# A selective-scan kernel: one TensorE task moved by one slot, one ScalarE task by four

## The chip, the cores and the metric

The kernel runs on one core of one Trainium2 chip. The metric is the device time of one execution in microseconds (us). The profile shows TensorE as PE (its weight loads as PEld), VectorE as DVE, ScalarE as ACT, GpSimd as POOL and SyncE, which issues most transfers, as SP.

## The reference

The input is x of 4 batches, 1024 tokens and 256 channels. The program computes

```
x = x + 0.5 * ffn(layernorm(x))
x = x + mamba(layernorm(x))
x = x + 0.5 * ffn(layernorm(x))
```

The change is inside mamba, whose core is, for 512 inner channels e and 16 states n:

```
xn    = rmsnorm(layernorm(x));  skip = xn @ skip_w.T;  x = xn @ in_w.T
x     = silu(causal_conv4(x))
delta = softplus((x @ wd1.T) @ wd2.T + wd2_b)         # wd1: 64 rows
B, C  = x @ wB.T, x @ wC.T                            # 16 values each per token
h[t]  = exp(delta[t] * A) * h[t-1] + delta[t] * x[t] * B[t]
y[t]  = sum over n of h[t] * C[t]
out   = resid + ((y + D * x) * silu(skip)) @ out_w.T
```

## The kernel before, in words

`mamba` splits the 4 x 1024 tokens into 8 segments of 512 (`i` = 0 to 7; two halves of a batch follow each other, and an odd segment takes over the state of the even one before it). A segment is worked through in 32 units `K` (`UNITS`), 16 states for the inner channels 0 to 255 and then 16 for 256 to 511. Each unit holds two blocks `j` of 128 channels x 512 tokens. So a unit is one state of 256 channels. In it

- ACT computes `exp(delta*A)` into `a_bank[K % 2]`, two instructions (`decay`, L970). Since there are two such banks, `decay(K)` waits until DVE has finished with unit K-2. In even segments ACT also saves the last column of the state (`keep_carry(K-2)`, L982), before `decay(K)`.
- POOL computes `delta*x*B` (`drive`, L1174).
- DVE runs the recurrence, two scans (`scan`, L1303), and for 10 of 16 states multiplies by C itself (`weigh`, L1315, into `hc`, a ring of 3). For the other 6 (states 0, 2, 5, 7, 10, 12) the scan goes to `hid` and POOL multiplies by C (L1186, into `hc_pool`).
- PE adds the products up in `y_bank` by an identity matrix (`add_up`, L1480): unit K-1 in slot K where DVE weighed it, unit K-3 where POOL did.

Beside this, each segment prepares the next: its projections, convolution and step sizes are pieces of work given to fixed slots `k` = 0 to 31 by two dictionaries, `PLACES` for PE and `AT` for the other engines. Every engine runs its program in order: in slot k of the loop ACT emits `decay(K)`, then `prepare` (`accumulate`, `silu`, `project`, `step_size`, `softplus`), then `gate_half` (the tanh of the gate), then `turn` (`standardise` into `xn_tok`, `take_turned`, `standardise` of x_tok). PE emits `feed_through` (D*x, the start of a new sum in `y_bank`, L1468, in slots 2 and 18), then the `add_up`s, then the planned work of the slot.

The work that matters here, with its slots:

- ACT, slot 17: four `silu`s (L1055, L1051), with a table load ahead of them and one behind them.
- DVE, slot 17: `finish` (L1325) reads the sum of the first 16 units out of `y_bank`. `feed_through` waits for it.
- PE, slot 17: `xproj` (L1448), four matmuls of the `x` just made. The result is read by ACT's `project` in slot 20 (L1063), which gives `proj`: the input of `dt` and, through a DMA of SP, the B and C rows of the next segment.
- PE, slots 20 to 23: `dt` 0 to 3 (L1452), each read by ACT's `step_size` in slots 22 to 25 (L1068). Two banks alternate, so `dt` 2 waits for `step_size` 0 and `dt` 3 for `step_size` 1.
- ACT, slot 25: after `step_size` 3 the two `softplus`es (L1075), with a table load ahead, and one behind them for the next `decay`.
- ACT, slots 21 and 22: `standardise` into `xn_tok` (L992) for the segment after next, two instructions per slot. PE transposes the result in slots 27 and 28 (L1431). This work exists in segments 0 to 5 only; the preparation of a next segment exists in segments 0 to 6.

Of the kernel before, what the change touches and what calls it, by code (L numbers as in the profile page):

```python
# [718 lines left out]
def mamba(nc, mem, bc_rows):  # L719
# [27 lines left out]
        "out": ((6, 6), (7, 7)),  # L747
        "skip": ((9, 9), (10, 10), (24, 24), (25, 25)),
        "taps": ((), (), (12, 12, 13, 13), (13, 13, 14, 14)),
        "xproj": ((17, 17),),  # L750
        "dt": ((20,), (21,), (22,), (23,)),
        "turn": ((27,), (28,)),
    }
# [8 lines left out]
        "proj": (20,),  # L762
        "step": (22, 23, 24, 25),
        "softplus": (25,),
        "xn_tok": (21, 22),
        "xn": (29, 30),
        "z": (30, 31),
        "conv": (2, 3),
# [72 lines left out]
    with ExitStack() as ctx:  # L841
# [39 lines left out]
        xn_tok = tmp_u[:, 0:2, :].rearrange("p a (b d) -> p (a b) d", d=DIM)  # L881
# [615 lines left out]
def build(nc, x_in, w256_in, w512_in, w128_in, w64_in, out):  # L1497
    with ExitStack() as ctx:
        sb = lambda n, s, d=F32: ctx.enter_context(nc.sbuf_tensor(n, s, d))
        mem = {  # L1500
            "x_tok": sb("x_tok", [P, TILES, DIM]),
            "w256": sb("w256", [P, KD, W256_COLS]),
            "w512": sb("w512", [P, KE, W512_COLS]),
            "w128": sb("w128", [P, W128_COLS]),
            "w64": sb("w64", [RANK, W64_COLS]),
            "ident": sb("ident", [P, P]),
            "eps": sb("eps", [P, 1]),
            "moments": sb("moments", [P, TILES, 2]),
            "late": sb("late", [P, 4, 2, BANK]),
            "coef": sb("coef", [P, 2, 12, BT]),  # L1510
        }
        load_sem = {n: ctx.enter_context(nc.semaphore(f"load_{n}")) for n in (
            "x", "x0", "x1", "x2", "x3", "weights", "late_weights", "ident")}
        ins = {
            "x": x_in.rearrange("b (t p) d -> p (b t) d", p=P),
            "w256": w256_in.rearrange("(k p) f -> p k f", p=P),
            "w512": w512_in.rearrange("(k p) f -> p k f", p=P),
            "w128": w128_in, "w64": w64_in,
        }
        setup(nc, mem, load_sem, ins)  # L1520
        ffn(nc, mem, "f1", load_sem, None, measured=(), leave_late=True)
        mamba(nc, mem, nc.dram_tensor("bc_rows", [2, 2 * STATE, BANK], F32, kind="Internal").ap())
        ffn(nc, mem, "f2", None, out.rearrange("b (t p) d -> p (b t) d", p=P), measured=(0, 1),
            leave_late=False)
# [34 lines left out]
```

## Time and profile before

| | |
|---|---|
| median of 3 runs | 1292.46 us (1291.24 to 1292.56) |
| profiled execution | 1291.24 us, span of its instructions 1289.5 us |
| PE busy | 1085.8 us, 84% of the span |
| DVE busy | 1160.1 us, 90% |
| ACT busy | 762.3 us, 59% |
| POOL busy | 852.9 us, 66% |
| granted TensorE clock, mean | 0.962 of 2.4 GHz |

The two ffn parts take the first 190 us and the last 180 us about; DVE's first scan starts at 223.1 us and the last at 1094.4 us. Busy shares are means over these stages. In the timeline views "start us, us, engine line op out<-in xcount" stand in this order, and in brackets the idle time ahead of the instruction with what ended it. A matmul of fp32 appears as two records, so the two matmuls of one `add_up` are "x4". Neighbouring records overlap by up to 0.1 us in these rows, so the distance between two starts is the better measure of what one costs.

### The profile page before, as it was taken

Reading aid. Unit: us, or ns where it says so; the run is one execution under the profiler, and the core shown is the slowest. Engines: PE = TensorE matmul, PEld = TensorE weight load, DVE = VectorE, ACT = ScalarE, POOL = GpSimd, SP = SyncE. Lnnn points to the kernel's source line nnn. Section 1 sums busy time; section 2 is a strip of 40 time slices with the busy share of each in tenths; the row PEclk is TensorE's granted clock in tenths of the full one; section 3 lists DMA queues with packets and bytes.
Section 4 is the critical chain, followed back from the end, with each engine's and each line's share of the span. In section 5 each row is a group of like instructions: output and inputs, shape, how many; then the busy total and the mean of one; then the engine's idle time right before and its main releaser. Section 6 shows DMA issues by size and latency. Waiting matters only on the chain. (4 is left out here: it accounts for less than half of the span.)

```text
span 1289.5 us, 11061 instructions
## 1 busy us (share of the span) xinstructions
PE 1085.8 (84%) x2800; PEld 476.4 (37%) x2800; DVE 1160.1 (90%) x1727; ACT 762.3 (59%) x1298; POOL 852.9 (66%) x374
## 2 busy tenths in 40 slices
PE   3999747689799889979989988998996977899974
PEld 2444213234343344335334434433532523444421
DVE  3765899999999999999999999999999999675587
ACT  2656658748546756854764784575575443366665
POOL 0000002989999999999999999999999998000000
PEclk9999988789999999999999999999999988899997
DMA  6000002345344545444454444544444442000003
GB/s 212 1 1 0 1 1 97 117 155 172 132 161 134 178 132 181 158 137 164 141 163 156 163 143 153 163 165 146 155 158 163 163 163 82 1 1 1 1 1 131
DMA packets 48000, 146.57 MB, mean 114 GB/s; under 512 B 5504, under 2 KB 14336, under 8 KB 47936
## 3 DMA queue, kind: packets, MB, share of 16 engines
q1 hardware_dynamic: 47440, 145.03, 33.6%
q10 hardware_dynamic: 496, 0.82, 0.2%
q8 instruction: 23, 0.38, 0.1%
q14 instruction: 41, 0.34, 0.1%
HBM read 141.05 MB, written 4.72 MB: 113 GB/s over the span
## 5 line engine op out<-in xcount | busy, mean ns | idle before, releaser
L1174 POOL TENSOR_TENSOR late<-m_dx,m_brow 128x1024 f32<-128x1024 f32 x256 | 596.5, 2354 | 4.5 <-DVE m_a_bank L1303 4.3
L970 ACT ACTIVATE m_a_bank<-m_delta,m_negA 128x512 f32<-128x512 f32 x512 | 335.1, 683 | 178.8 <-DVE m_hc L1315 139.3
L1480 PE MATMUL m_y_bank<-m_hc,ident 128*128 128x512 f32 x640 | 324.5, 632 | 84.6 <-DVE m_hc L1315 84.4
L1186 POOL TENSOR_TENSOR m_hc_pool<-m_hid,m_crow 128x1024 f32<-128x1024 f32 x96 | 225.7, 2351 | 16.2 <-DVE m_hid L1303 15.9
L1480 PEld LDWEIGHTS m_y_bank<-m_hc,ident 128*128 128x128 f32 x640 | 119.5, 197 | 263.5 <-DVE m_hc L1315 148.5
L1315 DVE TENSOR_TENSOR m_hc<-m_a_bank,m_crow 128x512 f32<-128x512 f32 x320 | 203.8, 681 | 0.0
L1303 DVE TENSOR_TENSOR_SCAN m_a_bank<-m_a_bank,m_carry,late 128x512 f32<-128x512 f32 x160 | 196.8, 1280 | 0.0
L1303 DVE TENSOR_TENSOR_SCAN m_a_bank<-m_a_bank,late 128x512 f32<-128x512 f32 x160 | 186.5, 1212 | 0.0
L1480 PE MATMUL m_y_bank<-m_hc_pool,ident 128*128 128x512 f32 x384 | 183.9, 602 | 0.3 <-POOL m_hc_pool L1186 0.3
L1195 POOL TENSOR_TENSOR m_dx<-m_delta,m_x 128x1024 f32<-128x1024 f32 x16 | 37.7, 2357 | 216.3 <-ACT m_delta L1075 216.3
L1303 DVE TENSOR_TENSOR_SCAN m_hid<-m_a_bank,m_carry,late 128x512 f32<-128x512 f32 x96 | 118.0, 1275 | 0.0
L1303 DVE TENSOR_TENSOR_SCAN m_hid<-m_a_bank,late 128x512 f32<-128x512 f32 x96 | 112.0, 1210 | 6.1 <-ACT m_a_bank L970 6.1
L1437 PE MATMUL m_w_bank<-m_xn,w 128*128 128x512 f32 x240 | 112.5, 596 | 2.6 <-DVE m_dx L1355 2.6
L1480 PEld LDWEIGHTS m_y_bank<-m_hc_pool,ident 128*128 128x128 f32 x384 | 73.4, 194 | 91.7 <-issue 88.6
L432 PE MATMUL f_pair<-f_h,w 128*128 128x512 f32 x192 | 93.1, 613 | 7.7 <-ACT f_h L549 7.7
L982 ACT ACTIVATE m_carry<-m_a_bank 128x2 f32<-128x2 f32 x80 | 13.5, 169 | 110.3 <-DVE m_hc L1315 110.1
L1437 PEld LDWEIGHTS m_w_bank<-m_xn,w 128*128 128x128 f32 x240 | 44.9, 190 | 62.8 <-issue 53.2
L481 PE MATMUL f_pair<-f_z,w 128*128 128x512 f32 x128 | 65.4, 592 | 0.0
L549 ACT ACTIVATE f_h<-f_a,w 128x512 f32<-128x512 f32 x96 | 63.6, 712 | 1.0 <-DVE f_a L271 1.0
L1457 PE MATMUL m_w_bank<-w,m_gate 128*128 128x256 f32 x256 | 57.8, 379 | 1.5 <-DVE m_gate L1325 1.5
L256 DVE TENSOR_SCALAR f_cpl<-f_cpl,f_slope,f_base 128x512 f32<-128x512 f32 x32 | 17.4, 543 | 42.2 <-ACT f_cpl L581 42.1
L432 PEld LDWEIGHTS f_pair<-f_h,w 128*128 128x128 f32 x192 | 34.2, 191 | 56.9 <-issue 38.9
(156 smaller groups left out, 1302.7 us busy)
## 6 DMA issues: line engine op xcount, KB each, us to landing
m_brow<-bc_rows SPq DMA_DIRECT2D x128, 512.0 KB, 4.9
m_crow<-bc_rows SPq DMA_DIRECT2D x128, 512.0 KB, 4.0
x_tok<-x_in SPq DMA_DIRECT2D x4, 1024.0 KB, 8.4
out<-x_tok SPq DMA_DIRECT2D x3, 1024.0 KB, 4.4
w<-w_in SPq DMA_DIRECT2D x1, 1024.0 KB, 11.7
out<-x_tok SPq DMA_DIRECT2D x4, 256.0 KB, 2.1
w<-w_in SPq DMA_DIRECT2D x1, 750.0 KB, 10.4
w<-w_in ACTq DMA_DIRECT2D x1, 512.0 KB, 5.7
```

The source lines that it names most:

```text
L432: last = nc.tensor.matmul(pair[2][:, h, :], w(w256, W256, "w2", k), h1[:, k, half(h)], start=k == 0, stop=k == KD - 1)
L481: last = nc.tensor.matmul(out[:, m, :], second, z[:, b % 2, 1, half(n)], start=False, stop=True)
L549: nc.scalar.activation(h1[:, m, half(h)], source, ACT.Gelu, bias=w128[:, o:o + 1]).then_inc(h1_ready, 1)
L970: nc.scalar.activation(a_bank[K % 2][:, j, :], delta[:, i % 2, c, :], ACT.Exp, scale=negA[:, c, n:n + 1]).then_inc(S["a"], 1)
L1174: nc.gpsimd.tensor_tensor(u[:, K % U_RING, :, :], dx[:, i % 2, 2 * q:2 * q + 2, :], brow[:, K // 2 % ROW_RING, K % 2, :].unsqueeze(1).to_b ...
L1186: nc.gpsimd.tensor_tensor(hc_pool[:, before % POOL_RING, :, :], hid[:, before % POOL_RING, :, :], crow[:, K // 2 % ROW_RING, K % 2, :].uns ...
L1195: nc.gpsimd.tensor_tensor(dx[:, p % 2, cs], delta[:, p % 2, cs], x[:, p % 2, cs], ALU.mult)\
L1303: nc.vector.tensor_tensor_scan(hid[:, pool_before(K) % POOL_RING, j, :] if by_pool(K) else a, a, u[:, K % U_RING, j, :], 0.0 if i % 2 == 0 ...
L1315: nc.vector.tensor_tensor(hc[:, before % HC_RING, j, :], a_bank[K % 2][:, j, :], crow[:, K // 2 % ROW_RING, K % 2, :], ALU.mult).then_inc( ...
L1437: op = nc.tensor.matmul(b, w256[:, part, o:o + P], xn[:, (p if kind == "in" else i) % 2, part, :], start=part == 0, stop=part == KD - 1)
L1457: op = nc.tensor.matmul(b[:, part * DIM:(part + 1) * DIM], gate[:, d, at:at + P], col("out", d, DIM), start=d == 0, stop=d == KE - 1)
L1480: op = nc.tensor.matmul(y_bank[:, j, :], ident[:, :], source[:, before % ring, j, :], start=False, stop=K % PASS == PASS - 1)
```

## The change

Two entries of the slot tables differ. `xproj` is emitted by PE in slot 18 instead of 17, hence behind `feed_through` and `add_up(17)` of that slot instead of ahead of them. The `standardise`s into `xn_tok` are emitted by ACT in slots 25 and 26 instead of 21 and 22, hence in slot 25 between the `softplus`es and `decay(26)`, and in slot 26 between `gate_half` 2 and `decay(27)`. No instruction is added or removed, and no buffer changes.

```
--- before.py
+++ after.py
@@ -747,7 +747,7 @@
         "out": ((6, 6), (7, 7)),
         "skip": ((9, 9), (10, 10), (24, 24), (25, 25)),
         "taps": ((), (), (12, 12, 13, 13), (13, 13, 14, 14)),
-        "xproj": ((17, 17),),
+        "xproj": ((18, 18),),
         "dt": ((20,), (21,), (22,), (23,)),
         "turn": ((27,), (28,)),
     }
@@ -762,7 +762,7 @@
         "proj": (20,),
         "step": (22, 23, 24, 25),
         "softplus": (25,),
-        "xn_tok": (21, 22),
+        "xn_tok": (25, 26),
         "xn": (29, 30),
         "z": (30, 31),
         "conv": (2, 3),
```

## Rows read from the trace of the kernel before

**Rows 1.** Busy time by stretch: us, then PE, PEld, DVE, ACT, POOL, clock, DMA

```profile
333.00:443.00 110.00, 98.95 (x243) 43.81 (x241) 109.93 (x127) 65.65 (x105) 106.65 (x47) 0.99 0.45 154
```

**Rows 2.** DVE's waits from 223 to 1108 us: total, times, longest

```profile
DVE m_hid L1303 <- ACT m_a_bank L970: 6.1, 8, 1.0
```

**Rows 3.** Timeline of DVE in segment 2: finish, unit 24, unit 26

```profile
509.76 1.28 DVE L1325 SCALAR_TENSOR_TENSOR m_gate<-m_y_bank,m_gate 128x512 f32<-128x512 f32 x2
...
528.68 2.32 DVE L1303 TENSOR_TENSOR_SCAN m_a_bank<-m_a_bank,late 128x512 f32<-128x512 f32 x2
...
536.57 2.34 DVE L1303 TENSOR_TENSOR_SCAN m_hid<-m_a_bank,late 128x512 f32<-128x512 f32 x2 [0.96 <-ACT m_a_bank L970]
```

**Rows 4.** Timeline of PE in segment 2, slots 17 to 22

```profile
508.88 3.67 PE L1448 MATMUL m_w_bank<-m_x,w 128*96 128x512 f32 x8
512.39 1.88 PE L1468 MATMUL m_y_bank<-m_x,m_diag_d 128*128 128x512 f32 x4
514.10 1.88 PE L1480 MATMUL m_y_bank<-m_hc,ident 128*128 128x512 f32 x4
...
524.55 1.98 PE L1452 MATMUL m_w_bank<-m_proj,w 64*128 64x512 f32 x4
```

**Rows 5.** Timeline of ACT in segment 2, slots 21 to 26

```profile
518.98 1.08 ACT L992 ACTIVATE m_tmp_u<-x_tok,m_shift_n,m_scale_n 128x256 f32<-128x256 f32 x2
...
525.71 0.69 ACT L1068 ACTIVATE m_delta<-m_w_bank,w 128x512 f32<-128x512 f32 x1 [0.17 <-PE m_w_bank L1452]
...
526.82 1.30 ACT L970 ACTIVATE m_a_bank<-m_delta,m_negA 128x512 f32<-128x512 f32 x2
...
530.34 0.67 ACT L1068 ACTIVATE m_delta<-m_w_bank,w 128x512 f32<-128x512 f32 x1
...
535.75 1.30 ACT L970 ACTIVATE m_a_bank<-m_delta,m_negA 128x512 f32<-128x512 f32 x2
```

**Rows 6.** Timeline of DVE in segment 1: finish, unit 26

```profile
402.30 1.29 DVE L1325 SCALAR_TENSOR_TENSOR m_gate<-m_y_bank,m_gate 128x512 f32<-128x512 f32 x2
...
428.29 2.46 DVE L1303 TENSOR_TENSOR_SCAN m_hid<-m_a_bank,m_carry,late 128x512 f32<-128x512 f32 x2
```

**Rows 7.** Timeline of PE in segment 1: xproj, dt 1 and 2

```profile
400.32 3.67 PE L1448 MATMUL m_w_bank<-m_x,w 128*96 128x512 f32 x8 [0.54 <-ACT m_x L1051]
...
416.72 1.98 PE L1452 MATMUL m_w_bank<-m_proj,w 64*128 64x512 f32 x4
```

**Rows 8.** Timeline of ACT in segment 1: step_size 1 and 3, decay(26)

```profile
417.88 0.69 ACT L1068 ACTIVATE m_delta<-m_w_bank,w 128x512 f32<-128x512 f32 x1 [1.32 <-PE m_w_bank L1452]
...
422.06 0.69 ACT L1068 ACTIVATE m_delta<-m_w_bank,w 128x512 f32<-128x512 f32 x1
...
427.38 1.30 ACT L970 ACTIVATE m_a_bank<-m_delta,m_negA 128x512 f32<-128x512 f32 x2
```

**Rows 9.** Timeline of PE: the feed_through of slot 2 in segment 2

```profile
455.39 1.98 PE L1468 MATMUL m_y_bank<-m_x,m_diag_d 128*128 128x512 f32 x4 [1.44 <-DVE m_gate L1325]
```

**Rows 10.** ACT's groups by line: table loads ahead of the prologue's table_of

```profile
L1007 ACT ACT_TABLE_LOAD x2 | 2.6, 1283 | 0.0
```

**Rows 11.** Timeline of DVE in segment 6, unit 26

```profile
972.21 2.34 DVE L1303 TENSOR_TENSOR_SCAN m_hid<-m_a_bank,late 128x512 f32<-128x512 f32 x2 [0.96 <-ACT m_a_bank L970]
```

**Rows 12.** Timeline of PE: add_ups behind long waits

```profile
272.62 3.78 PE L1480 MATMUL m_y_bank<-m_hc,ident 128*128 128x512 f32 x4 [6.32 <-DVE m_hc L1315]
...
542.98 3.47 PE L1480 MATMUL m_y_bank<-m_hc,ident 128*128 128x512 f32 x4 [2.43 <-DVE m_hc L1315]
...
760.79 2.83 PE L1480 MATMUL m_y_bank<-m_hc,ident 128*128 128x512 f32 x4 [2.43 <-DVE m_hc L1315]
...
978.61 1.98 PE L1480 MATMUL m_y_bank<-m_hc,ident 128*128 128x512 f32 x4 [2.86 <-DVE m_hc L1315]
```

**Rows 13.** Busy time by stretch, columns as in rows 1: around 542.98

```profile
542.00:548.00 6.00, 5.02 (x11) 2.47 (x12) 6.00 (x8) 4.34 (x10) 6.00 (x3) 0.72 0.41 139
508.00:530.00 22.00, 21.41 (x47) 7.85 (x46) 21.36 (x25) 18.31 (x36) 21.39 (x10) 1.00 0.47 158
```

More of the change, by code:

```diff
@@ L749, in mamba @@
         "taps": ((), (), (12, 12, 13, 13), (13, 13, 14, 14)),
-        "xproj": ((17, 17),),
+        "xproj": ((18, 18),),
         "dt": ((20,), (21,), (22,), (23,)),
@@ L764, in mamba @@
         "softplus": (25,),
-        "xn_tok": (21, 22),
+        "xn_tok": (25, 26),
         "xn": (29, 30),
```

## The prediction

> **What bounds the kernel now.** I read the busy time by stretch first. In a stretch of 110 us that is nearly all of segment 1 DVE is busy for 109.93, with POOL close behind at 106.65 [rows 1]. Then DVE's waits: in the 885 us of that stage its scans wait for ACT for 6.1 us in 8 places, never over 1.0, and never for POOL [rows 2]. So DVE sets the pace, and what the change does to the time is what it does to DVE's waits. There is no other work of DVE's that could be drawn forward into a wait, as it runs in order. Then the timelines of DVE, PE and ACT around slots 17 to 26, since the moved tasks stand there. In even segments DVE waits in unit 26 (0.96 us in segment 2, [rows 3]) for `decay(26)`, which stands behind the softpluses. In odd segments it does not wait, but only just: `decay(26)` starts at 427.38 and the scan at 428.29 [rows 6, 8], a distance of 0.91, where the even segment, in which the scan did wait, has 536.57 - 535.75 = 0.82 [rows 3, 5]. The odd margin is thus 0.09 us.
>
> **Part one, the standardise pair in slot 25.** Its two instructions take 1.08 us as a record, 0.98 in distance of starts once the 0.1 of overlap is off [rows 5]. They leave slot 21, where ACT has time to spare, and come to stand between softplus and `decay(26)`, where nothing covers them: in even segments scan(26) waits already, so 0.98 us is added; in odd ones 0.98 - 0.09 = 0.89. The pair of slot 26 stands behind `decay(26)` and the tanh. `decay(27)` then starts 1.24 + 0.5 + 0.98 + 0.25 = 2.97 us after `decay(26)` (an estimate: a decay pair, whose record is 1.30 [rows 5], a tanh, the standardise pair and the carry), and its first half is there 0.82 later, at 3.8. DVE starts scan(27) 0.82 + 2.25 (the scans of unit 26, 2.34 as a record [rows 3]) + 0.6 (one gate instruction) = 3.7 us after `decay(26)`. So it costs 0.1 at most, taken as nothing. Does the Identity of `standardise` behind softplus need a table load? In the prologue `step_size`, also Identity, follows the Softplus load of `table_of` and has no load of its own (the two loads of L1007 [rows 10], one of them for Softplus, are all there is ahead of it). So none.
>
> Does leaving slots 21 and 22 give something back? Segment 6 has no `standardise` at all in these slots, and its scan(26) waits the same 0.96 us [rows 11]. So ACT's work there is not in the chain that ends in `decay(26)`: nothing is given back.
>
> **Part two, xproj behind feed_through.** Before, PE uses the time in which DVE runs unit 17 and `finish` for xproj: in segment 2 it starts at 508.88, feed_through follows at 512.39, add_up(17) at 514.10 [rows 4]. Afterwards feed_through comes first, and it waits for `finish`, as it does in slot 2 already [rows 9]. `finish` starts at 509.76 and its record is 1.28 us long [rows 3], so PE stands until about 511.1, 2.2 us more than the 508.88 of before. From there: feed_through 1.8, add_up(17) 1.7, xproj 3.5 at most (3.4 without the wait for its input), all from distances of starts in [rows 4]. xproj starts at 514.6 instead of 508.88 and ends at 518.1. The next task, add_up(16), thus starts 2.25 later than before. What is behind it in PE's queue, in order: add_up(16), add_up(19), dt 0, add_up(20), add_up(18), dt 1, dt 2, add_up(22), dt 3. PE is 97% busy in this stretch (21.41 of 22 us, [rows 13]), so only its short waits for DVE absorb something: dt 1 comes 1.8 late, at 526.3 instead of 524.55 [rows 4].
>
> What ACT does about it: `project` in slot 20 stands until 518.1 and still lets `decay(21)` through in time (an estimate: ready at 519.9, wanted at 520.8). `step_size` 1 now waits for dt 1 and starts 1.8 late, at 527.5 instead of 525.71. `decay(24)` behind it starts 0.84 later, at 528.35 instead of 526.82 [rows 5]; its first half is there at 529.2, and scan(24), at 528.68 before [rows 3], waits 0.5. From `decay(24)` on ACT runs without a pause (2.1 us to `decay(25)`, 1.24 to `step_size` 3), so `step_size` 3 starts at 531.7 instead of 530.34: 1.35 late. softplus and its loads keep that. With part one `decay(26)` comes 1.35 + 0.98 = 2.3 late, and so does scan(26), the 0.5 at unit 24 included. Even segment: 2.3 us; segment 6, which has no standardise, 1.35.
>
> Odd segment: `finish` starts at 402.30 [rows 6], feed_through at 403.65, xproj at 407.2 instead of 400.32 [rows 7]. The same steps give dt 1 at 418.9 instead of 416.72, `step_size` 1 at 420.05 instead of 417.88, scan(24) just in time, and dt 3 done at 423.9, hence `step_size` 3 at 423.95 instead of 422.06 [rows 7, 8]: 1.9 late. With 0.98 and less the margin of 0.09, scan(26) comes 2.8 late.
>
> Sum without the clock: segments 0, 2, 4 at 2.3 (6.9), segment 6 at 1.35, segments 1, 3, 5 at 2.8 (8.4): 16.65 us. Nothing gives it back, as DVE has no idle time elsewhere to shrink. POOL gains slack from it. SP sees `proj` 3.5 us later, but its transfer of the rows stands about ten units behind in its queue. The ring `hc` needs add_up(19) by unit 24: also far off.
>
> **The granted clock.** PE now gets a new pause ahead of feed_through: in segment 2 from 508.88 at the latest to 511.1, 2.2 us; in segment 1, where xproj had itself waited 0.54 [rows 7], from 399.8 to 403.65, 3.9 us. The trace shows what pauses can do: behind idle times of 6.32, 2.43 and 2.43 us an add_up took 3.78, 3.47 and 2.83 us where it takes 1.98, and behind 2.86 us it took 1.98 [rows 12]. The granted clock around the second is 0.72 as a mean of 1.0 (2.4 GHz) and 0.5 (1.2 GHz) [rows 13]. A fall costs 0.85 to 1.8 us of PE, 1.4 as a mean of the three. In slots 18 to 24 PE's lateness goes on to DVE one for one, as worked out. The three odd pauses are longer than the 2.86 that passed without a fall, so I take a fall in each, and one in the four even pauses of 2.2: 4 x 1.4 = 5.6 us. Bounds: none (0), and all seven at 1.8 (12.6).
>
> The Trainium skill, TensorE: Matmul & The Clock Gate, section on HAM oscillation, tells of kernels whose waits between bursts of matmuls put the engine back to half clock before each burst. By that rule every new pause would cost; the trace agrees for three of the four rows of [rows 12] and disagrees for the second longest pause.
>
> The sum is 1291.24 (the profiled execution's own time, 1.7 above its span) + 16.65 + 5.6 = 1313.5 us. This execution was the fastest of three, 1.2 below the median, so a median might lie up to 1 higher; I leave it at 1313.
>
> **The rivals.** *No fall of the clock*: the same mechanism at 1291.2 + 16.65 = 1307.9. For it: pauses of 2.86 us pass without one. *A fall in each pause*, which is what the skill's rule would say: 7 x 1.4 = 9.8, 1317.7; against it the same row. *xproj is absorbed*: PE catches up before dt 1, and only the standardise pair costs: 3 x 0.98 + 3 x 0.89 = 5.6, 1296.8. It would need PE to idle 1.8 us between slots 18 and 21, and it idles 0.6 in all of 22 us [rows 13]. *Faster*: ACT's own load is what delays `decay(26)`, so that 2.16 us less in slots 21 and 22 and 0.98 more in slot 25 net 1.2 us and remove the waits in unit 26 of the four even segments, 0.96 each [rows 3, 11]: 3.8, giving 1287.4. It decides if `step_size` 1 no longer waits for PE; against it, segment 6 and the waits for PE of 0.17 and 1.32 in [rows 5, 8]. *No difference*: only if the moved tasks ended before what they delay, 1291.
>
> **How the numbers follow.** Forecast with three to five falls 0.45; none to two falls 0.21; six or seven 0.14; xproj absorbed 0.10; dearer than all this 0.04; faster 0.03; no difference 0.03. The first three are one mechanism. Its low end is the sum without falls and with 0.4 less in each of 7 segments, 1305; its high end 1291.2 + 16.65 + 12.6 = 1320.5. Drawn a little towards the absorbed case the range is 1302 to 1320. Within 0.2% (2.6 us) nothing can be told from no change. Faster 0.03, same 0.04, slower 0.93.
>
> **What would show it.** The page after: DVE's total wait for ACT's L970 rises from 6.1 to about 28, with one wait near 1.8 to 2.8 in unit 26 of segments 0 to 5 and one near 0.5 or more in unit 24 of even ones. PE waits on L1325 ahead of L1468 in slot 18 in segments 0 to 6, about 2.2 and 3.9 us. `step_size` 1 waits about 2 us for PE. Odd segments become longer by 2.8 to 4.2, segment 7 by nothing. L992 has no table load. I am wrong if PE is found idle between xproj and dt 1, if scan(26) waits for less than 0.9 more, or if half-clock stretches do not stand behind the new pauses.

## The result: 1.84% slower, and the profile after

The changed kernel takes 1316.64 us (median of 4 runs, 1315.49 to 1318.98) against 1292.51 us before (4 runs): a ratio of 1.0184, 95% interval 1.0167 to 1.0202. The profiled execution took 1316.35 us with a span of 1314.6 us, 25.1 more than before. The forecast was 1313.0, in a range of 1302 to 1320.

Busy times have hardly moved (DVE 1162.0 us for 1160.1, ACT 760.6 for 762.3), so nearly all of this is waiting. First the waits of DVE over the scan stage, as in [rows 2]:

```profile
DVE m_hid L1303 <- ACT m_a_bank L970: 23.9, 15, 2.8
DVE m_a_bank L1303 <- ACT m_a_bank L970: 6.4, 7, 1.2
```

Together 30.3 us instead of 6.1: 24.2 us more of waits of the scans for ACT's `decay`. They are not simply 24.2 of the 25.1. DVE's first scan starts at 223.92 us instead of 223.07, and its last `finish` at 1125.93 instead of 1098.93. The kernel before:

```profile
1098.93 1.29 DVE L1325 SCALAR_TENSOR_TENSOR m_gate<-m_y_bank,m_gate 128x512 f32<-128x512 f32 x2 [2.08 <-PE m_y_bank L1480]
```

The changed kernel:

```profile
1125.93 1.29 DVE L1325 SCALAR_TENSOR_TENSOR m_gate<-m_y_bank,m_gate 128x512 f32<-128x512 f32 x2 [2.08 <-PE m_y_bank L1480]
```

So the scan stage has grown from 875.9 to 902.0 us, by 26.1: 24.2 of waits, and about 2.0 in which DVE counts as busy. These 2.0 are spread as 0.3 over each of segments 0 to 5 and 0.1 over segment 6. In part they follow from the waits, as an instruction behind a wait does not overlap by 0.1 with the one ahead of it. The stage began 0.9 later, and what follows it was 1.9 shorter (188.7 us for 190.6), which no wait of the scans explains: over all eleven profiled executions of this document the end takes 188.6 to 188.9 us in five and 190.1 to 190.6 in six.

Where the waits stand is seen in DVE's timeline, here every scan of segment 2 and of segment 1 that waited (compare [rows 3] and [rows 6]):

```profile
417.50 2.46 DVE L1303 TENSOR_TENSOR_SCAN m_hid<-m_a_bank,m_carry,late 128x512 f32<-128x512 f32 x2 [0.77 <-ACT m_a_bank L970]
...
426.77 2.47 DVE L1303 TENSOR_TENSOR_SCAN m_a_bank<-m_a_bank,m_carry,late 128x512 f32<-128x512 f32 x2 [0.91 <-ACT m_a_bank L970]
...
436.31 2.46 DVE L1303 TENSOR_TENSOR_SCAN m_hid<-m_a_bank,m_carry,late 128x512 f32<-128x512 f32 x2 [2.35 <-ACT m_a_bank L970]
...
519.71 2.34 DVE L1303 TENSOR_TENSOR_SCAN m_hid<-m_a_bank,late 128x512 f32<-128x512 f32 x2 [0.64 <-ACT m_a_bank L970]
...
529.55 2.34 DVE L1303 TENSOR_TENSOR_SCAN m_hid<-m_a_bank,late 128x512 f32<-128x512 f32 x2 [0.67 <-ACT m_a_bank L970]
...
538.79 2.35 DVE L1303 TENSOR_TENSOR_SCAN m_a_bank<-m_a_bank,late 128x512 f32<-128x512 f32 x2 [1.24 <-ACT m_a_bank L970]
...
548.54 2.34 DVE L1303 TENSOR_TENSOR_SCAN m_hid<-m_a_bank,late 128x512 f32<-128x512 f32 x2 [2.81 <-ACT m_a_bank L970]
```

These are units 21, 24 and 26 of segment 1, and units 18, 21, 24 and 26 of segment 2. Before, segment 1 had no wait at all, and segment 2 those of unit 18 (0.64) and unit 26 (0.96, [rows 3]). Why ACT is late there is in the queues of PE and ACT. PE in segment 2, slots 18 to 20 (compare [rows 4]):

```profile
519.12 2.41 PE L1468 MATMUL m_y_bank<-m_x,m_diag_d 128*128 128x512 f32 x4 [2.37 <-DVE m_gate L1325]
521.32 3.19 PE L1480 MATMUL m_y_bank<-m_hc,ident 128*128 128x512 f32 x4
524.35 3.60 PE L1448 MATMUL m_w_bank<-m_x,w 128*96 128x512 f32 x8
527.78 1.88 PE L1480 MATMUL m_y_bank<-m_hc_pool,ident 128*128 128x512 f32 x4
```

feed_through waits 2.37 us for `finish`; then it and add_up(17) take 5.23 us (519.12 to 524.35) where they took 3.5 before; only then comes xproj, and add_up(16) behind it starts 8.66 us after feed_through. ACT in the same segment, slots 20 to 26 (compare [rows 5]):

```profile
527.98 0.59 ACT L1063 ACTIVATE m_proj<-m_w_bank 96x512 f32<-96x512 f32 x1 [4.31 <-PE m_w_bank L1448]
...
537.15 0.69 ACT L1068 ACTIVATE m_delta<-m_w_bank,w 128x512 f32<-128x512 f32 x1 [2.51 <-PE m_w_bank L1452]
...
543.31 2.00 ACT L1075 ACTIVATE m_delta<-m_delta 128x1024 f32<-128x1024 f32 x2
545.22 1.08 ACT L992 ACTIVATE m_tmp_u<-x_tok,m_shift_n,m_scale_n 128x256 f32<-128x256 f32 x2
546.20 0.15 ACT L982 ACTIVATE m_carry<-m_a_bank 128x2 f32<-128x2 f32 x1
546.43 1.28 ACT L970 ACT_TABLE_LOAD   x1
547.72 1.30 ACT L970 ACTIVATE m_a_bank<-m_delta,m_negA 128x512 f32<-128x512 f32 x2
```

`project` stands for 4.31 us and `step_size` 1 for 2.51 instead of 0.17. Behind softplus come the two `standardise`s, 545.22 to 546.20, without a table load of their own. The clock over three of the new pauses (columns as in [rows 1]):

```profile
403.00:411.00 8.00, 4.14 (x7) 1.60 (x6) 8.00 (x10) 6.73 (x10) 7.88 (x4) 0.81 0.61 202
518.00:524.00 6.00, 4.88 (x8) 2.11 (x9) 5.36 (x6) 5.07 (x9) 5.38 (x3) 0.72 0.58 175
...
859.00:867.00 8.00, 7.50 (x11) 3.17 (x12) 8.00 (x9) 2.92 (x5) 7.87 (x5) 0.61 0.45 149
```

In each the granted clock was at its lower level, 1.2 GHz, for a part of the stretch.

### The profile page after: what moved, and what is told of

Its sections match the earlier page's. It is cut to its first block and busy times, and to the rows that moved or that the text cites. A ratio compares the mean times of both kernels' runs of the same rounds, so it can differ in the third digit from the quotient of the medians.

```text
span 1314.6 us, 11061 instructions
## 1 busy us (share of the span) xinstructions
PE 1090.7 (83%) x2800; PEld 479.5 (36%) x2800; DVE 1162.0 (88%) x1727; ACT 760.6 (58%) x1298; POOL 853.1 (65%) x374
## 5 line engine op out<-in xcount | busy, mean ns | idle before, releaser
L970 ACT ACTIVATE m_a_bank<-m_delta,m_negA 128x512 f32<-128x512 f32 x512 | 334.5, 683 | 165.8 <-DVE m_hc L1315 127.3
L1186 POOL TENSOR_TENSOR m_hc_pool<-m_hid,m_crow 128x1024 f32<-128x1024 f32 x96 | 225.7, 2351 | 25.1 <-DVE m_hid L1303 24.7
L1468 PE MATMUL m_y_bank<-m_x,m_diag_d 128*128 128x512 f32 x64 | 41.2, 777 | 39.6 <-DVE m_gate L1325 39.6
```

The costliest lines, as they stand in the source:

```text
L970: nc.scalar.activation(a_bank[K % 2][:, j, :], delta[:, i % 2, c, :], ACT.Exp, scale=negA[:, c, n:n + 1]).then_inc(S["a"], 1)
L1186: nc.gpsimd.tensor_tensor(hc_pool[:, before % POOL_RING, :, :], hid[:, before % POOL_RING, :, :], crow[:, K // 2 % ROW_RING, K % 2, :].uns ...
L1468: nc.tensor.matmul(y_bank[:, j, :], diag_d[:, 2 * q + j, :], x[:, i % 2, 2 * q + j, :], start=True, stop=False)
```

## The experiments

Nine runs follow, each set with runs of the kernel before on the same chip; ratios are to that kernel, with a 95% interval. The waits are those of all scans for ACT's L970, and the table lists by segment how much more of them there is than before (worked out from the brackets in DVE's timelines of one profiled execution of each):

| kernel | seg 0 | 1 | 2 | 3 | 4 | 5 | 6 | sum |
|---|---|---|---|---|---|---|---|---|
| full change | 2.4 | 4.0 | 3.8 | 3.9 | 3.7 | 5.2 | 1.2 | 24.2 |
| xproj_only | 1.3 | 3.9 | 1.2 | 3.1 | 1.2 | 2.9 | 1.2 | 14.7 |
| xn_tok_only | 1.1 | 0.8 | 1.0 | 0.8 | 1.0 | 0.8 | 0.0 | 5.4 |
| pause_filled | 2.5 | 2.5 | 2.2 | 2.5 | 2.2 | 2.5 | 1.2 | 15.6 |
| xproj_ahead_of_add | 2.6 | 4.1 | 2.2 | 4.8 | 2.2 | 4.8 | 1.2 | 21.9 |

**xproj_only**

```
-        "xproj": ((17, 17),),
+        "xproj": ((18, 18),),
```

> xproj in slot 18, xn_tok left in slots 21 and 22. Theory (two parts that add up: the standardise pair costs its own 0.98 us ahead of decay(26) in segments 0 to 5, xproj the rest of 24.1): 24.1 - 5.9 = 18.2 us over before, ratio 1.014; DVE waits in units 21 and 24 as in the full change, in unit 26 0.98 less each. Rival A (the standardise pair is what delays; xproj only fills waits that are there anyway): ratio 1.000 to 1.003. Rival B (the pair is hidden once PE is late): ratio 1.018, as the full change.

Measured: ratio 1.0123 (1.0107 to 1.0138), 1309.31 us. That excludes both rivals, and also the theory's 1.014, by a little. The reason is in the trace. In segments 2 and 4 PE's pause was again 2.37 us, but the feed_through behind it was not slowed, unlike in the full change:

```profile
518.37 1.98 PE L1468 MATMUL m_y_bank<-m_x,m_diag_d 128*128 128x512 f32 x4 [2.37 <-DVE m_gate L1325]
```

So two falls of the clock are missing, and unit 21 waits only in the odd segments. The even segments show xproj's part without a fall, 1.2 to 1.3 us each; the odd ones, with a fall each, 2.9 to 3.9.

What one fall costs can be read from the distance between the starts of feed_through and xproj. In segment 0 of the full change, where no fall came, it is 298.17 - 294.63 = 3.54 us; in segments 1 and 5 it is 5.24 and 6.39:

```profile
294.63 1.98 PE L1468 MATMUL m_y_bank<-m_x,m_diag_d 128*128 128x512 f32 x4 [1.38 <-DVE m_gate L1325]
...
298.17 3.60 PE L1448 MATMUL m_w_bank<-m_x,w 128*96 128x512 f32 x8
...
407.33 3.26 PE L1468 MATMUL m_y_bank<-m_x,m_diag_d 128*128 128x512 f32 x4 [3.86 <-DVE m_gate L1325]
...
412.57 3.60 PE L1448 MATMUL m_w_bank<-m_x,w 128*96 128x512 f32 x8
...
859.50 3.78 PE L1468 MATMUL m_y_bank<-m_x,m_diag_d 128*128 128x512 f32 x4 [3.86 <-DVE m_gate L1325]
...
865.89 3.60 PE L1448 MATMUL m_w_bank<-m_x,w 128*96 128x512 f32 x8
```

Put beside the added waits of the same segment, PE's loss comes out of DVE's waits one for one in the odd segments:

| kernel, segment | feed_through to xproj | over 3.54 | added waits | waits less that |
|---|---|---|---|---|
| full change, 1 | 5.24 | 1.70 | 4.03 | 2.33 |
| full change, 3 | 5.05 | 1.51 | 3.85 | 2.34 |
| full change, 5 | 6.39 | 2.85 | 5.20 | 2.35 |
| xproj_only, 1 | 6.06 | 2.52 | 3.89 | 1.37 |
| xproj_only, 3 | 5.24 | 1.70 | 3.06 | 1.36 |
| xproj_only, 5 | 5.09 | 1.55 | 2.91 | 1.36 |

What is left is the same each time, 2.3 us for both moves and 1.4 for xproj alone, and the difference is the 0.98 of the standardise pair. A fall cost 1.5 to 2.9 us here.

**xn_tok_only**

```
-        "xn_tok": (21, 22),
+        "xn_tok": (25, 26),
```

> xn_tok in slots 25 and 26, xproj left in slot 17. Theory: 3 x 0.98 + 3 x 0.89 = 5.6 us over before, ratio 1.0043, all of it in DVE's wait at unit 26 of segments 0 to 5, segment 6 unchanged at 0.96. Rival A (the pair is the larger part): ratio over 1.009. Rival C (ACT's relief in slots 21 and 22 pays part of it back): ratio 1.000 to 1.002.

Measured: ratio 1.0031 (1.0019 to 1.0044), about 4 us. The wait grew by 5.4 us in the profile. The theory's 1.0043 lies in the interval, rival A does not; rival C's upper end, 1.002, just touches it, but the trace decides against it, as no wait became shorter and segment 6, which has no `standardise`, kept its 0.96. The even case:

```profile
542.36 2.34 DVE L1303 TENSOR_TENSOR_SCAN m_hid<-m_a_bank,late 128x512 f32<-128x512 f32 x2 [1.94 <-ACT m_a_bank L970]
```

1.94 less 0.96 is 0.98, the pair's length to the hundredth. In odd segments it is 0.80.

**pause_filled**

With both entries as in the change, in PE's loop:

```
+                if core(i) and prep(i) and k == 17:
+                    signal, count = released(former((i, "xproj", 0)))
+                    pe.wait_ge(S[signal], count)
+                    for d in range(4 if i % 2 else 2):
+                        pe.wait_ge(S["x"], (i + 1) * KE + d + 1)
+                        nc.tensor.matmul(bank_of((i, "xproj", 0))[0:XROWS, :], col("xproj", d, XROWS),
+                                         x[:, (i + 1) % 2, d, :], start=True, stop=True)
                 for w in PLAN:
```

> The full change, with PE kept busy in the new pause: in slot 17 it runs matmuls of xproj whose result is thrown away (two in even segments, four in odd ones), in slot 18 the real ones. Nothing is left out of the computation. Theory (falls of the granted clock behind the new pauses cost about 1.5 us in each of segments 1 to 5): the clock stays at 1.0 behind slot 17, and the kernel is 6 to 8 us faster than the full change: about 1309 us, ratio 1.0125 to 1.0135; units 21 no longer wait. Rival (the falls cost nothing, the lateness of xproj and the pair are the whole 24): ratio stays at 1.018 or rises, as PE has more to do.

Measured: ratio 1.014 (1.0124 to 1.0155), 1311.92 us, so 4.7 us less than the full change by the medians, 5.7 by the ratios and 6.6 by the profiled executions (1309.72 against 1316.35). In the profiles the scan stage alone, from the first scan to the last `finish`, is 9.0 us shorter (893.0 us for 902.0); the rest of the difference lies outside it. The ratio lies a little above the theory's 1.0125 to 1.0135, which overlaps the interval; the rival's 1.018 is excluded. PE does more work and the kernel is faster. The clock in segment 1, and with it the time of feed_through, is whole:

```profile
400.00:414.00 14.00, 13.47 (x32) 5.40 (x31) 14.00 (x17) 10.07 (x14) 12.70 (x6) 1.00 0.41 150
```

```profile
404.65 3.67 PE L1497 MATMUL m_w_bank<-m_x,w 128*96 128x512 f32 x8 [0.53 <-ACT m_x L1051]
408.17 1.88 PE L1468 MATMUL m_y_bank<-m_x,m_diag_d 128*128 128x512 f32 x4
409.88 1.88 PE L1480 MATMUL m_y_bank<-m_hc,ident 128*128 128x512 f32 x4
```

The first line is the discarded work; feed_through and add_up(17) take 1.71 and 1.72 us to the next start where the full change has 3.06 and 2.18 in that segment. No unit 21 waits any more. The waits are 21.7 us, 15.6 more than before, and 8.6 less than in the full change. That puts the two moves a little too high: in segments 0, 1, 3 and 5 the discarded work ends so late that feed_through starts 0.2 us later behind `finish` than in the full change (408.17 - 406.64 = 1.53 us after its start, instead of 407.33 - 405.99 = 1.34), and segment 0, which has no fall in either, waits 0.1 more. By the table above an odd segment costs 2.3 without a fall, not 2.5. So the two moves alone cost about 15.0 us of waits (2.4 + 3 x 2.3 + 2 x 2.2 + 1.2), and the other 9.2 are the clock's.

**xproj_ahead_of_add**, with both entries as in the change, in PE's loop:

```
                 if core(i) and K % PASS == 2:
                     feed_through(K // PASS)
+                for w in PLAN:
+                    if w[:2] == (i, k) and w[2] == "xproj":
+                        work(i, *w[2:])
                 if 0 <= K - 1 < TOTAL and not by_pool(K - 1):
                     add_up(K - 1)
...
-                    if w[:2] == (i, k):
+                    if w[:2] == (i, k) and w[2] != "xproj":
                         work(i, *w[2:])
```

> The full change, but xproj stands between feed_through and add_up(17) in slot 18, so it ends 1.7 us earlier while dt 0 to 3 have as much in front of them as in the full change. Theory (the cost runs through PE's queue to dt 1 and step_size 1; the waits at unit 21 are an earlier payment of the same lateness): DVE no longer waits at unit 21, its waits at unit 24 grow instead, total within 2 us of the full change, ratio 1.0165 to 1.0185. Rival (ACT's stand in project is a cost of its own): 4.6 us less, the sum of the waits at unit 21, ratio 1.0145 to 1.0155.

Measured: ratio 1.018 (1.0163 to 1.0198), as the theory had it; the rival is excluded. The pauses of segments 1, 3 and 5 had their falls, those of 2 and 4 had not. So the fair comparison is by odd segments, where ACT stands less long in `project` (4.90 us instead of 5.64 in segment 3, though the fall cost PE more here). Units 23, 24 and 26 of segment 3:

```profile
649.01 2.46 DVE L1303 TENSOR_TENSOR_SCAN m_hid<-m_a_bank,m_carry,late 128x512 f32<-128x512 f32 x2 [0.25 <-ACT m_a_bank L970]
653.69 2.47 DVE L1303 TENSOR_TENSOR_SCAN m_a_bank<-m_a_bank,m_carry,late 128x512 f32<-128x512 f32 x2 [2.23 <-ACT m_a_bank L970]
663.24 2.46 DVE L1303 TENSOR_TENSOR_SCAN m_hid<-m_a_bank,m_carry,late 128x512 f32<-128x512 f32 x2 [2.35 <-ACT m_a_bank L970]
```

In the full change unit 21 of this segment waited 0.59; here unit 21 does not wait at all, and unit 24 takes 2.23 instead of 0.91. Summed over segments 1, 3 and 5 it is 13.8 us here and 13.1 there, where the rival has 3.3 less. The difference is the clock's: in these three segments the falls cost PE 6.7 us here and 6.1 there (feed_through, xproj and add_up(17) together, against 6.97 without a fall), which leaves 7.1 and 7.0. The lateness is one, in PE's queue up to `dt`, and the waits only show where it is paid. Segments 2 and 4 together have 3.2 us less, and yet the time is that of the full change: in this execution the scan stage began 1.6 us later (first scan at 225.5 against 223.9), and what follows the stage took 1.5 us longer. So the ratio alone would not have proved the point; the waits do.

**second_pair_only**

```
-        "xn_tok": (21, 22),
+        "xn_tok": (21, 26),
```

> Only the second standardise pair is moved, from slot 22 to slot 26; the first stays in 21, xproj in 17. Theory (a pair behind decay(26) is covered by scan(26) and the gate): within 0.1% of before. Rival (the pair costs its 0.98 us there too): 5.9 us, ratio 1.0045.

Measured: ratio 0.9999 (0.9986 to 1.0012). The waits in units 18 and 26 of segments 2, 4 and 6 are unchanged (0.65 and 0.96); segment 0 has one wait of 1.27 where it had 0.19 and 1.05, so that the sum is 6.1 us as before. The pair behind `decay(26)` is covered.

**change_again**, the full change in one more execution.

> The full change once more, to see which of the new pauses are followed by half clock in another execution. Theory: behind the pauses of 3.9 us in segments 1, 3 and 5 always; behind those of 2.4 us in segments 2, 4 and 6 in some executions and not in others, so that the wait at unit 21 of segments 2 and 4 may be missing. Rival: the same segments as in the first profile, 2 and 4 included.

Measured: 1316.21 us, and the same five segments as in the first profile: feed_through took 3.31, 2.46, 3.47, 3.15 and 3.78 us in segments 1 to 5 and 1.98 in 0 and 6. So the theory's second half found no support: the falls behind the 2.37 us pauses stood at the same places in both executions of this program. In xproj_only and xproj_ahead_of_add, of which one execution each was profiled, the same pauses of segments 2 and 4 had none. Whether the program decides or the moment in the execution is open with so few, and what places the falls was not settled. Behind the pauses of 3.85 us a fall came in all four executions that have them, 12 of 12.

**steps_one_slot_early**, on the kernel before:

```
-        "dt": ((20,), (21,), (22,), (23,)),
+        "dt": ((19,), (20,), (21,), (22,)),
...
-        "proj": (20,),
-        "step": (22, 23, 24, 25),
+        "proj": (19,),
+        "step": (21, 22, 23, 24),
```

> The kernel before with proj, dt 0 to 3 and step_size 0 to 3 one slot earlier (proj 19, dt 19 to 22, step_size 21 to 24), so that step_size 3 no longer stands between decay(25) and softplus. Theory (what stands between decay(25) and decay(26) on ACT sets scan(26) in even segments): about 0.6 us less wait at unit 26 in each of four even segments, 2.4 us in all, ratio 0.998, if PE delivers dt 1 and dt 3 in time. Rival (PE is the chain: dt comes too late for the earlier slots): unit 24 begins to wait and the ratio is 1.000 or more.

Measured: ratio 1.0007 (0.9996 to 1.0018); 0.998 is excluded, and no loss is shown either. The waits fell from 6.1 to 4.4 us (unit 26 of segment 2 from 0.96 to 0.63): about 0.3 per segment and not the 0.6 of `step_size` 3, since `step_size` 2 now waits 0.89 us for PE in slot 23. The profiled execution lost more than that in segment 0: small DVE instructions stood 3.4 us longer (last section), and a scan waited 1.2 us for POOL. That led to the last two kernels.

**late_norms_on_pool**, on the kernel before. In segment 0 DVE makes the scales of the second half of the tokens, in slots 5 and 10, with instructions of 128x16. Here POOL makes the products and sums, in seven instructions for DVE's six, and DVE keeps the two reciprocals. Shown in part:

```
+            def norms_late(part):                       # POOL
...
+                    nc.gpsimd.tensor_tensor(square, rstd[:, ts], rstd[:, ts], ALU.mult).then_inc(S["square"], 1)
...
+                nc.gpsimd.tensor_tensor(shift_n[:, ts], shift[:, ts], rrms[:, ts], ALU.mult).then_inc(S["rstd"], 1)
...
+                if K in (9, 18):
+                    norms_late(K // 18)
...
-                if K in (5, 10):                        # DVE
-                    norms(1, K // 10)
+                if K in (5, 14):
+                    norms(1, K // 14)
...
-                for n, t in ((2, 4), (3, 8)):           # ACT, the square roots
+                for n, t in ((2, 4), (3, 12)):
```

> The kernel before, with the six small products and sums of 128x16 for the second half of the tokens made by POOL (slots 9 and 18 of segment 0) instead of DVE (slots 5 and 10); DVE keeps the two reciprocals. Theory (these small DVE instructions, 3.2 and 6.2 us together in the profile of before where they take 0.16 us each when undisturbed, stand until a POOL instruction of 2.35 us ends): DVE's stream is 8 to 9 us shorter, ratio 0.993 to 0.994. Rival (POOL is as full as DVE and pays for them with its own 2.35 us work): ratio 0.998 to 1.000.

Measured: ratio 0.9939 (0.9925 to 0.9953), 1285.17 us. DVE is busy for 9.2 us less than before:

```profile
PE 1078.0 (84%) x2800; PEld 473.5 (37%) x2800; DVE 1150.9 (90%) x1721; ACT 762.5 (59%) x1298; POOL 854.5 (67%) x381
```

The theory holds as to its ratio, and the rival is right in part: the scans now wait for POOL, 4.1 us for `late`, most of it once in segment 0 (second line; line numbers have moved by 25), and 1.0 us once for `hc_pool`.

```profile
DVE m_hid L1328 <- ACT m_a_bank L970: 5.5, 7, 1.0
DVE m_a_bank L1328 <- POOL late L1174: 4.1, 2, 3.4
```

This version beats both kernels.

**late_norms_and_steps**, the same with the edit of steps_one_slot_early.

> The same with proj, dt and step_size one slot earlier. Theory (the disturbed small instructions hid the gain of the earlier steps): 1.7 us less wait at unit 26 beside the 8 to 9 us, ratio 0.992. Rival (the earlier steps cost elsewhere what they give): same ratio as late_norms_on_pool.

Measured: ratio 0.9945 (0.993 to 0.9959), not told apart from late_norms_on_pool. The wait for ACT is 5.1 us instead of 5.5. So the earlier steps gain nothing that shows; the theory that disturbed instructions hid their gain fell.

## Why the prediction was nearly right, step by step

*DVE sets the pace, and only its waits count*: right in the main. 24.2 of the stage's 26.1 us are waits for ACT, and POOL and SP cost nothing. The forecast had no term for the other 2.0 us of the stage, for its later start (0.9) or for the shorter end (-1.9); that they sum to only 1.0 us in the profiled executions is luck.

*The standardise pair in slot 25*: right as a mechanism. 0.98 in even segments as forecast; 0.80 in odd ones for 0.89, as the odd margin was 0.18 and not 0.09. Together 5.4 us for 5.6. That the pair in slot 26 is free and that nothing comes back from slots 21 and 22 was right (second_pair_only, xn_tok_only).

*xproj behind feed_through*: right as a mechanism, a little too dear. Without falls of the clock both parts cost about 15.0 us for a forecast of 16.65: even segments 2.2 to 2.4 for 2.3, odd ones 2.3 for 2.8, segment 6 1.2 for 1.35. In pause_filled unit 24 waits 0.30 in even segments for 0.5, and 0.17 in odd ones, where it was forecast to be just in time. The new pauses were 3.85 us in odd segments for 3.9 and 2.37 in segments 2, 4 and 6 for 2.2, but only 1.38 in segment 0.

*`project` lets `decay(21)` through in time*: right only where the clock does not fall. With a fall unit 21 waited 0.59 to 1.93 us. I had not carried the clock's price through this step. It did not change the sum, since it is paid out of the same lateness (xproj_ahead_of_add).

*The granted clock*: the step with the largest error, a term mis-sized. Forecast were four falls at 1.4 us, 5.6 in all; there were five, and 9.2 us. Three of the short pauses were 2.37 us, of which two had a fall where I had taken one; and four of the falls cost PE 1.5 to 1.7 us each: feed_through and add_up(17) took 5.24 us in segment 1 and 5.23 in segment 2, against 3.54. In segment 5 the low level lasted longer (0.61 over 859 to 867 us) and cost 2.85. My 1.4 counted only the first add_up behind each pause in [rows 12], and the work behind it was slowed too: behind the add_up of 760.79 in the kernel before, the next one took 2.35 us instead of 1.88:

```profile
764.27 2.35 PE L1480 MATMUL m_y_bank<-m_hc_pool,ident 128*128 128x512 f32 x4
```

The two errors have opposite signs, 1.7 too much and 3.6 too little, and the forecast total of 22.3 us of waits came out at 24.2: nearer than its terms, which is luck in part.

*The rivals.* "xproj is absorbed" (1296.8) fell: PE had no idle time between slots 18 and 21. "Faster" fell at its own point of decision, as `step_size` 1 waits for PE longer than before. "A fall in each pause" came closer by its sum, 9.8 us against 9.2 measured, but by seven falls at too low a price: of the six pauses over 2 us five had a fall here, and of the same six in xproj_only three, and the pause of 1.38 us had none. The Trainium skill (TensorE: Matmul & The Clock Gate, section on HAM oscillation) tells of waits for DMA that are longer than the short pauses here; that every new pause would cost was my own extension of it, and the traces do not bear it out.

## What to carry to other kernels

A task moved by one slot moves past everything that is emitted in between. Here it was a wait for `finish`, which turned time in which PE did xproj into a pause. The lateness then ran down a queue that was 97% busy, through two in-order engines, to the one that sets the pace; look for slack at the end of such a chain, not at the moved task. Where a pause of a few microseconds in PE's queue lies ahead of work that somebody waits for, add the price of the slower clock; work that is thrown away can be cheaper than the pause.

## What the runs showed of the hardware

A fall of the granted clock to 1.2 GHz came behind two of three pauses of only 2.37 us in one program, in both of its profiled executions, and behind none of them in two other programs (one execution each), and behind 12 of 12 pauses of 3.85 us. A fall cost the critical queue 1.5 to 1.7 us in six of the eight cases of the first profile and xproj_only, and 2.5 and 2.9 in the other two.

The other surprise was small DVE instructions. In the kernel before, with POOL busy, DVE's timeline has

```profile
262.70 0.22 DVE L1233 RECIPROCAL m_rrms<-m_roots 128x16 f32<-128x16 f32 x1
262.95 5.80 DVE L1235 SCALAR_TENSOR_TENSOR m_shift<-moments,m_rstd 128x16 f32<-128x16 f32 x1
268.68 0.16 DVE L1237 SCALAR_TENSOR_TENSOR m_scale_n<-m_rstd,m_rrms 128x16 f32<-128x16 f32 x1
```

and POOL's, in the same stretch,

```profile
257.16 6.96 POOL L1174 TENSOR_TENSOR late<-m_dx,m_brow 128x1024 f32<-128x1024 f32 x3
264.09 2.33 POOL L1186 TENSOR_TENSOR m_hc_pool<-m_hid,m_crow 128x1024 f32<-128x1024 f32 x1
266.39 2.33 POOL L1174 TENSOR_TENSOR late<-m_dx,m_brow 128x1024 f32<-128x1024 f32 x1
271.47 2.35 POOL L1174 TENSOR_TENSOR late<-m_dx,m_brow 128x1024 f32<-128x1024 f32 x1 [2.75 <-DVE m_a_bank L1303]
```

An instruction on 16 columns takes 5.80 us, or 0.16, and it ends when an instruction of POOL ends (268.75 and 268.72). The Trainium skill (SBUF — State Buffer, section "Who interferes with whom") says that a DVE instruction with two inputs in SBUF contends with a GpSimd instruction that reads SBUF, and that the ports they share are an exclusive lock. The trace agrees with that for the end, and shows more: DVE did not get its turn at POOL's two earlier ends, 264.1 and 266.4, but only when POOL had nothing to run (its next instruction waited 2.75 us for DVE, last line). That is not so each time: the DVE instruction at 245.75 us, 2.27 us long, ended at 248.02, an end of POOL's behind which POOL went on at once (247.94). In steps_one_slot_early the same kind of instruction stood for 7.87 us:

```profile
245.51 7.87 DVE L1226 SCALAR_TENSOR_TENSOR m_roots<-m_rstd 128x16 f32<-128x16 f32 x1
```

The large ones among these few instructions sum to 9.0 us in the kernel before (0.97, 2.27 and 5.80) and to 12.4 in steps_one_slot_early (7.87, 2.35 and 2.20). That difference is more than some of the effects studied here, and it is why a ratio within 0.2% of 1 was not read without the waits beside it.
